# First attention: half of each first pair of row maxima read from an SBUF copy that ScalarE makes

**Profiler page.** One profiled execution on the slowest core, in us unless ns is written; L12 is line 12 of the kernel. 1 busy time (PEld: TensorE's weight loads), 2 busy tenths in 40 slices (PEclk: granted clock), 3 DMA queues, 4 the chain that ended last, 5 costly groups with the idle time before them and its releaser, 6 DMA issues.

```text
span 504.3 us, 13570 instructions
## 1 busy us (share of the span) xinstructions
PE 477.5 (95%) x5109; PEld 376.4 (75%) x5113; DVE 357.4 (71%) x992; ACT 292.7 (58%) x1000; POOL 235.7 (47%) x331
## 2 busy tenths in 40 slices
PE   3999999999999999999999999799989999999996
PEld 2576666747678877888778777688757897899995
DVE  6788999787686668666686665857867779535553
ACT  3666656555676677666777657665674445513332
POOL 6664635145366554475544755233331990081430
PEclk9999999999999999999999999999999999999999
DMA  8900000000001110011000000022201200010001
GB/s 229 238 9 3 3 3 3 3 7 1 4 2 34 33 36 6 29 34 34 4 3 1 3 3 3 0 66 66 65 1 51 78 1 1 2 41 4 2 1 43
DMA packets 21872, 14.48 MB, mean 29 GB/s; under 512 B 5928, under 2 KB 21136, under 8 KB 21808
## 3 DMA queue, kind: packets, MB, share of 16 engines
q1 hardware_dynamic: 20704, 13.31, 9.9%
q10 hardware_dynamic: 1104, 0.30, 0.3%
HBM read 12.30 MB, written 1.05 MB: 26 GB/s over the span
## 4 chain that ended last, share of the span: by engine, by line
PE 69%; DVE 11%; issue 8%; POOL 5%; ACT 4%; DMA 1%; DVEq 0%; POOLq 0%
PE bank L1814 10%; PE bank L1758 6%; PE bank L1585 5%; PE bank L1823 5%; PE bank L1578 5%; PE bank L1565 5%; PE bank L1537 5%; PE bank L1490 5%; PE bank L1548 4%; PE bank L1557 4%; PE bank L1830 3%; POOL work L459 2%; ACT work L1184 2%; DVE work L792 2%; DVE negmax L782 2%
## 5 line engine op out<-in xcount | busy, mean ns | idle before, releaser
L497 POOL TENSOR_TENSOR work<-work,rsum 128x496 f32<-128x496 f32 x64 | 64.2, 1014 | 122.2 <-DVE rsum L798 122.2
L1184 ACT ACTIVATE work<-bank,negmax 128x124 f32<-128x124 f32 x256 | 90.4, 392 | 52.4 <-DVE ipa_s L784 52.3
L532 POOL TENSOR_SCALAR work<-work,slot 128x128 f32<-128x128 f32 x64 | 50.3, 801 | 44.6 <-DVE slot L873 25.7
L1184 ACT ACTIVATION_READ_ACCUMULATOR work<-bank,negmax 128x1 f32 x256 | 60.1, 235 | 0.0
L1814 PE MATMUL bank<-work 128*128 128x256 f32 x224 | 53.4, 381 | 0.0
L1333 ACT ACTIVATE work<-bank 128x256 f32<-128x256 f32 x64 | 24.6, 385 | 40.8 <-PE bank L1814 30.3
L1033 DVE SCALAR_TENSOR_TENSOR work<-work,bank 128x256 f32<-128x256 f32 x64 | 26.9, 420 | 28.7 <-ACT work L1333 28.3
L305 DVE TENSOR_TENSOR x_all<-bank,x_all 128x128 f32<-128x128 f32 x16 | 4.7, 292 | 56.8 <-PE bank L1758 54.8
L480 POOL TENSOR_TENSOR work<-work 128x512 f32<-128x512 f32 (+2 forms) x48 | 39.3, 818 | 11.8 <-DVE work L754 9.3
L629 DVE TENSOR_REDUCE work<-bank 128x8 bf16<-128x1024 f32 x32 | 39.0, 1220 | 7.6 <-PE bank L1375 7.2
L1814 PEld LDWEIGHTS bank<-work 128*128 128x128 f32 x224 | 40.3, 190 | 4.7 <-DVE work L1036 0.2
(11 more groups left out here) (199 smaller groups left out, 1104.0 us busy)
## 6 DMA issues: line engine op xcount, KB each, us to landing
work<-in_L_ffn_w_dram SPq DMA_DIRECT2D x42, 128.0 KB, 2.4
x_all<-in_x_dram SPq DMA_DIRECT2D x4, 256.0 KB, 5.9
out_dram<-x_all SPq DMA_DIRECT2D x4, 256.0 KB, 2.5
ctx_all<-in_ctx_dram SPq DMA_DIRECT2D x4, 192.0 KB, 6.0
ctx_all<-in_L_ffn_w_dram SPq DMA_DIRECT2D x6, 128.0 KB, 2.2
work<-in_L_xattn_Wq_dram SPq DMA_DIRECT2D x1, 512.0 KB, 6.5
work<-in_L_xattn_Wo_dram SPq DMA_DIRECT2D x1, 512.0 KB, 8.5
work<-in_L_ffn_We_dram SPq DMA_DIRECT2D x1, 512.0 KB, 6.6
```

The lines of the kernel that those rows point to most:

```text
L497: pool.tensor_tensor(part, part, rsum1[:, b % 2, CH * n:CH * n + CH].unsqueeze(2).broadcast_to((128, CH, ORG)), ALU.mult).then_inc(Z.norm, 1)
L532: ins = pool.tensor_scalar(ohw_of(e)[:, k, :], count[:, :], slot[:, h, 0, k, e % E1:e % E1 + 1], slot[:, h, 1, k, e % E1:e % E1 + 1], ALU. ...
L1184: ins = act.activation(p1[:, b % 2, n, c, 0:ORG], blocks(bank[n])[:, c, 0:ORG], ACT.Exp, bias=negmax1[:, b % 2, h:h + 1], accum_out=sums1[ ...
```

**Starting point.**

| what | value |
|---|---|
| profiled execution, its own time | 506.04 us |
| its span in the trace | 504.3 us |
| granted TensorE clock | 1.00 |
| TensorE matmul busy | 477.5 us (95%) |
| VectorE busy | 357.4 us (71%) |
| ScalarE busy | 292.7 us (58%) |
| GpSimd busy | 235.7 us (47%) |
| reductions of the first attention, all | 39.0 us, 32 of 1220 ns mean |
| first and last start of such a reduction | 12.4 and 93.4 us |
| keys evicted by ScalarE (L1108), two rounds in a row | start at 60.02 and 65.34 us |
| masked keys by GpSimd (L455), the same two rounds | start at 60.46 and 65.78 us |

**Reference program.**

```python
def _L0_xattn_ref(x, y, wq, bq, wk, bk, wv, bv, wo, bo):
    q = (x @ wq + bq).reshape(B, Sq, H, D).transpose(0, 2, 1, 3)
    k = (y @ wk + bk).reshape(B, -1, H, D).transpose(0, 2, 1, 3)
    v = (y @ wv + bv).reshape(B, -1, H, D).transpose(0, 2, 1, 3)
    scores = jnp.einsum('bhqd,bhkd->bhqk', q, k) / jnp.sqrt(jnp.asarray(D, x.dtype))
    attn = jax.nn.softmax(scores, axis=-1)
    out = jnp.einsum('bhqk,bhkd->bhqd', attn, v)
    return out.transpose(0, 2, 1, 3).reshape(B, Sq, E) @ wo + bo

x = x + _L0_xattn_ref(_layernorm(x, axis=-1), ctx_768, ...)
```

**Change tried.** In rounds that handle the maxima of batch 2 and later, ScalarE copies bank 3 of the first pair to a bf16 tile in SBUF, between its evictions of the keys and of the queries. VectorE reduces bank 2 from PSUM, waits for the copy and reduces that from SBUF. TensorE's second pair of products waits for the reduction of bank 2 and for the copy. The second pair is reduced as before, in one instruction.

```diff
+        max_sb = sb("max_sb", [128, 512], BF16)
...
@@ VectorE, maxima0
                 to = negmax0[:, m % 2, :].rearrange("p (i r) -> p i r", i=4)[:, 2 * pair:2 * pair + 2, 0:CH]
+                if m >= 2 and pair == 0:
+                    dve.tensor_reduce(to[:, 0, :], blocks(bank[2]), X, ALU.max, negate=True).then_inc(A.maxed, 1)
+                    dve.wait_ge(A.max_sb, m - 1)
+                    dve.tensor_reduce(to[:, 1, :], blocks(max_sb), X, ALU.max, negate=True)
+                    return
                 dve.tensor_reduce(to, MAX0.rearrange("p i (g n) -> p i g n", g=CH), X, ALU.max, negate=True)\
                     .then_inc(A.maxed, 1)
@@ ScalarE, round0
                     act.activation(k0T[:, c % 4, :], TURN0[:, 256:384], ACT.Identity, bias=bk0[:, :]).then_inc(A.k_sb, 1)
+                    m = b + 1
+                    if m >= 2:
+                        act.wait_ge(A.smax, 2 * m + 1)
+                        act.wait_ge(A.maxed, 2 * m)
+                        act.activation(max_sb[:, :], bank[3][:, :], ACT.Copy).then_inc(A.max_sb, 1)
                     after(act, A.qm, c - 1)
                     act.activation(q0T[:, c % 2, :], TURN0[:, 128:256], ACT.Identity, bias=bq0[:, :]).then_inc(A.q_sb, 1)
...
+                if b == 14:
+                    act.wait_ge(A.smax, 2 * (b + 1) + 1)
+                    act.wait_ge(A.maxed, 2 * (b + 1))
+                    act.activation(max_sb[:, :], bank[3][:, :], ACT.Copy).then_inc(A.max_sb, 1)
@@ TensorE, maxima0
                 after(pe, A.maxed, 2 * m + pair)
+                if m >= 2 and pair == 1:
+                    pe.wait_ge(A.max_sb, m - 1)
```

More of the change, by code:

```diff
@@ L254, in build_program @@
         ln = named(sem, "ln", "stats mv veps rstd")
-        A = named(sem, "a", "ctx_tr cT xn xb tr xT qkv q_sb q_bf k_sb vm km qm smax maxed negT negT_sb "
+        A = named(sem, "a", "ctx_tr cT xn xb tr xT qkv q_sb q_bf k_sb vm km qm smax max_sb maxed negT negT_sb "
                             "score exp pv rsum o proj x_new stats")
```

**Estimate beforehand.** A 5.32 us round loop through keys, GpSimd's multiplications, normalisation, second reduction and TensorE was taken as the bound; minus 0.7 to 0 us over 14 rounds, perhaps plus 0.5 us in the last, gave 506.3 us, range 503.8 to 508.6 us.

**After the run.** About level: a run takes 0.23% less time than it did.

| what | before | after |
|---|---|---|
| median | 507.59 us (506.22 to 508.52, 20 runs) | 506.28 us (505.61 to 507.28, 20 runs) |
| ratio, 95% interval | 1 | 0.9977 [0.9968, 0.9987] |
| profiled execution, its own time; span | 506.04; 504.3 us | 507.10; 505.4 us |
| ScalarE busy | 292.7 us | 298.1 us |
| masked keys of a round (GpSimd) to the next, 44 to 76 us | 5.32 us | 5.32 us |

The kernel became 0.23% faster, within the half per cent that counts as no change. The two profiled executions must not be compared by their spans: the one after ran from 320 to 325 us at a granted clock of 0.66 (an average between the levels of 1.2 and 2.4 GHz), the one before at 1.00. At 312 us it was still 0.35 us ahead (the same group of TensorE starts at 311.91 and at 312.26 us); at 372 us it was 1.07 us behind (372.52 and 371.45 us).

The account below looks back on a forecast made before the run.

Parts of the forecast that it names:

- its step on the last rounds: Last rounds, with no normalisation to hide the longer first reduction in: perhaps plus 0.5 us.
- The normalisation waits for GpSimd, so spare time lies ahead of its end: VectorE's normalisation (1.07 us) ends only when GpSimd's masked queries end at 62.50 us; VectorE's spare time lies before that.
- The two halves end 0.15 us later, hidden: VectorE's first reduction: the SBUF half runs to about 61.55 us, 0.15 us later than before, hidden in the normalisation's wait.
- TensorE's second pair starts 0.2 us earlier: TensorE's second products may start near 61.3 instead of 61.51 us, but their values still wait before the turn.
- The copy takes 0.6 us: ScalarE's copy of 512 columns: estimated 0.6 us, starting at 60.27 us and landing near 60.9 us.
- The queries are still in time: ScalarE's queries come 0.6 us later, near 61.25 us, still ahead of 61.46 us, when GpSimd takes them.
- 0 to 0.05 us a round: Gain credited to each round of 5.32 us; over 14 rounds minus 0.7 to 0 us.
- The way to a faster end: Normalisation slips in ahead of the masked queries, which start only 0.05 us before it: near 503 us; over 0.5% faster, chance 0.16.
- The way to a slower end: GpSimd holds the SBUF reduction, which holds back masked queries: 0.6 us over 12 rounds, 7 us, 513.5 us; slower, chance 0.16.

**Why the prediction was right, but for its step on the last rounds.**

The main cause of the outcome, an end within 0.5% (506.28 us, ratio 0.9977 [0.9968, 0.9987]), is a wait that the change leaves in place. VectorE's normalisation of 128 columns stands between its two reductions and is held until just after GpSimd's masked queries end (it ends at 63.19 us, they at 63.10 us); the second reduction follows, and TensorE's turn of the maxima needs it. Freed banks let TensorE start its second products 0.42 us earlier in the round (0.95 instead of 1.37 us after the first reduction's start), and it then waited 0.46 us for the second reduction. With the normalisation put behind the second reduction the changed kernel took 500.59 us and its rounds 4.81 us; the kernel before with the same move took 506.14 us and 5.23 us a round. So the change is worth 0.42 us a round where it is not pinned, and nothing where it is.

That 506.28 us came out within 0.02 us of the 506.3 us forecast is luck. The forecast took off 0.2 us from 506.51 us, the median of 3 executions of the kernel before; over 20 executions that kernel has 507.59 us, and the change in the comparison is 1.2 us. Inside it a loss forecast for the last rounds was a gain.

The forecast went by these steps:

- "The normalisation waits for GpSimd, so spare time lies ahead of its end": right. It took 0.34 us where it stood behind both GpSimd multiplications or started well ahead of the second, and up to 1.20 us where they held it (0.88 us in the middle rounds of the changed kernel). The Trainium skill, in "SBUF — State Buffer", section "Who interferes with whom", says that VectorE in a two-port mode, which `tensor_scalar` can enter, and GpSimd lock each other out for a whole instruction, and that issue order decides who blocks. The traces agree in part: started 0.14 us ahead of the masked queries it took 0.34 us, 0.04 us behind them 1.07 us. But started 0.08 us ahead of them, while the masked keys still ran (the kernel with the reduction split and nothing copied), it took 1.20 us, so the order of the starts alone does not tell; and the masked queries that started 0.14 us behind a normalisation of 0.34 us took 1.09 instead of 1.04 us, so they lost 0.05 us and not the length of an instruction.
- "The two halves end 0.15 us later, hidden": the halves took 0.69 us each, and from the start of the first to the end of the second went 1.42 us, against 1.23 us before: 0.19 us. With the split alone it was 1.29 us; the rest is the wait for the copy. Hidden in the middle rounds, as said.
- "TensorE's second pair starts 0.2 us earlier": 0.42 us earlier in the round, twice as much; its wait in front of the turn took all of it.
- "The copy takes 0.6 us": 0.599 us. "The queries are still in time": they ended at 61.73 us, and the masked queries started at 62.06 us directly behind the masked keys.
- "0 to 0.05 us a round": 0.00 us; both kernels have 5.32 us.
- "Perhaps plus 0.5 us in the last rounds, which have no normalisation to hide in": this step failed, in sign: 0.93 us were gained. I looked at VectorE's longer first reduction and not at TensorE, which in these rounds had waited for the banks. Without a normalisation nothing pins the second reduction; it starts as soon as its products are there, and they come earlier. The last rounds took 12.49 instead of 13.42 us. With the change in those three rounds alone they took 12.50 us.
- The way to a faster end, the normalisation slipping in ahead of the masked queries, did occur, but in the kernel before and in its first two such rounds; with the change it started too late for that in those rounds.
- The way to a slower end, the reduction from SBUF held by GpSimd, did not occur: with a GpSimd multiplication running it took 0.69 us, like the one from PSUM. (The rounds with a normalisation that it was priced over are 11, not 12.)

The traces account for 0.93 us gained and 0.34 us lost, together 0.6 us of the 1.2 us that the ratio stands for. Much of the rest can lie in how often TensorE's granted clock fell during an execution. Of 29 executions of the kernel before that were taken with the experiments, six had a mean granted clock of 0.996 and a median of 508.32 us, the other 23 had 0.998 to 1.000 and 506.85 us. Of the 20 in the comparison, whose clocks are not on record, ten took 508.04 to 508.52 us and ten 506.22 to 507.14 us (median 506.82 us). Of the changed kernel's 20 only four had 0.996 (median 506.93 us); the other 16 have a median of 506.13 us. Without the executions that took over 508 us or had 0.996, the changed kernel is 0.69 us ahead, close to the 0.6 us of the traces. Whether the change makes the fall rarer or it was chance, no run tests.

The start-up also differs from trace to trace: the five other kernels began their first changed round 0.26 to 0.94 us later than the kernel before, with the same instructions up to there. The 0.34 us loss is seen in the first two rounds of the changed kernel and, as 0.33 us, in those of the kernel with the split alone, each time with a held normalisation. But the kernel changed in its last three rounds only lost 0.38 us in its early rounds with a normalisation of 0.34 us, so that the hold is not shown to be the cause.

**What to carry to other kernels.**

When a round's length does not move by a hundredth while its parts do, something pins it: find the instruction whose length varies with what another engine runs, here 0.34 to 1.20 us, and look at what stands right behind it. An earlier release upstream of such an instruction is worth nothing until the instruction is moved; moved first, the same change was worth 0.42 us a round. Cost the rounds in which the pinning instruction is missing on their own, as they show what the change is worth without it.

**What the runs showed of the hardware.**

A VectorE reduction of 512 columns took 0.69 us whether it read f32 from PSUM (692 ns) or bf16 from SBUF (686 ns), so moving its source bought no speed. One of 1024 columns took 1.21 to 1.23 us; two of 512 back to back from PSUM took 1.29 us from the first start to the second end, less than their sum of 1.37 us, so the second instruction cost 0.06 us. The Trainium skill, in "VectorE: DVE Perf Modes", section "The perf-mode tier table (the rule you actually need)", has `tensor_reduce` in its 1× mode for both types from SBUF and for every source in PSUM, and the two durations agree.

In the profiled execution of the changed kernel the granted clock fell to 0.66 over 5 us, late in the second attention; sixteen products that had taken 1.16 us at 1.00 took 2.08 us. It cost 1.4 us, more than the whole change. TensorE had been busy 117.3 of the 120 us in front of it, but in the kernel before it was busy 117.4 us of the same 120 us and its clock stayed at 1.00. Over many executions those with a mean granted clock of 0.996 took 1.5 us longer in the kernel before and 0.8 us longer in the changed kernel than the others.
